# Reordering the three products of a down adapter, and giving each its own wait

### What does this kernel compute?

```python
def _fused_linear(x, W, qa, qb, scale, w):
    out = x @ W.T
    a = jnp.einsum('th,krh->tkr', x, qa)
    b = jnp.einsum('tkr,khr->tkh', a, qb)
    mix = jnp.einsum('tkh,tk->th', b, w)
    return out + scale[None, :] * mix

def expert(muW, gW, gqa, gqb, gs, uW, uqa, uqb, us, dW, dqa, dqb, ds, w):
    xe = x + w @ muW.T
    gate = jax.nn.silu(_fused_linear(xe, gW, gqa, gqb, gs, w))
    up = _fused_linear(xe, uW, uqa, uqb, us, w)
    return _fused_linear(gate * up, dW, dqa, dqb, ds, w)
```

### What does the change do?

The main high product runs first and waits for `hiA` and for the buffer `pad`; the tail product follows behind its two waits; the main low product is last, behind `loA`. The same three products are accumulated in the same bank.

```diff
                 pe.wait_ge(hiA[n.p], n.now)
-                pe.wait_ge(loA[n.p], n.now)
+                pe.wait_ge(ad_sum[1 - n.p], n.last)
+                product(pad, [(ADt[:, n.w, 0, :], Ahi[n.p])], last=False)
                 pe.wait_ge(thiC[n.p], n.now)
                 pe.wait_ge(tloC[n.p], n.now)
-                pe.wait_ge(ad_sum[1 - n.p], n.last)
-                product(pad, [(ADt[0:CW, n.w, 1, :], tail2[0:CW, :]),
-                              (ADt[:, n.w, 0, :], Ahi[n.p]), (ADt[:, n.w, 0, :], Alo[n.p])]).then_inc(ad_mm[n.p], 1)
+                product(pad, [(ADt[0:CW, n.w, 1, :], tail2[0:CW, :])], first=False, last=False)
+                pe.wait_ge(loA[n.p], n.now)
+                product(pad, [(ADt[:, n.w, 0, :], Alo[n.p])], first=False).then_inc(ad_mm[n.p], 1)
```

### What did one profiled run look like?

One profiled execution on the slowest core, in us unless ns is written; L12 is line 12 of the kernel. 1 busy time (PEld: TensorE's weight loads), 2 busy tenths in 40 slices (PEclk: granted clock), 3 DMA queues, 4 the chain that ended last, 5 costly groups with the idle time before them and its releaser, 6 DMA issues.

```text
span 949.4 us, 15097 instructions
## 1 busy us (share of the span) xinstructions
PE 892.0 (94%) x3748; PEld 685.3 (72%) x3748; DVE 736.8 (78%) x1026; ACT 591.7 (62%) x940; POOL 390.7 (41%) x325
## 2 busy tenths in 40 slices
PE   4898899879999999999999999999999999999996
PEld 3776666657777777777777777777777777777774
DVE  6699987567777777777777777787788778778784
ACT  3666665656666666666666666666666666666663
POOL 4676675333334333433343434443344344433221
PEclk9999999989999999999999999999999999999998
DMA  6300111532233223322332232223222322222233
GB/s 214 105 23 23 29 38 25 164 80 68 68 112 93 68 68 112 92 68 68 110 92 68 71 107 92 68 73 108 90 72 69 115 83 71 74 61 71 77 100 132
DMA packets 39791, 78.77 MB, mean 83 GB/s; under 512 B 4640, under 2 KB 6048, under 8 KB 39776
## 3 DMA queue, kind: packets, MB, share of 16 engines
q1 hardware_dynamic: 39200, 78.43, 27.7%
q10 hardware_dynamic: 576, 0.17, 0.1%
HBM read 70.06 MB, written 8.52 MB: 83 GB/s over the span
## 4 chain that ended last, share of the span: by engine, by line
PE 58%; issue 12%; DVE 12%; ACT 8%; POOL 6%; DMA 1%; DVEq 1%; SPq 1%; POOLq 0%; ACTq 0%
PE ps L326 58%; ACT arena_r L546 4%; DVE arena_f L954 2%; DVE arena_f L951 2%; ACT arena_f L546 1%; POOL arena_r L1057 1%; DVE arena_f L982 1%; POOL arena_f L1097 1%; POOL arena_r L1062 1%; DVE arena_f L973 1%; DVE arena_r L984 1%; DVE arena_r L924 1%; ACT L607 1%; ACT arena_f L581 1%; DVE arena_f L796 1%
## 5 line engine op out<-in xcount | busy, mean ns | idle before, releaser
L546 ACT ACTIVATE arena_r<-arena_f 64x512 fp32r<-64x512 f32 (+4 forms) x490 | 310.4, 636 | 192.2 <-DVE arena_f L973 97.7
L326 PE MATMUL ps<-h_split,arena_r 128*128 (+3 forms) x1056 | 275.3, 400 | 4.5 <-DVE h_split L789 2.8
L1097 POOL TENSOR_TENSOR arena_f<-arena_f 128x512 f32<-128x512 f32 x64 | 82.8, 1293 | 410.8 <-ACT arena_f L690 410.8
L326 PE MATMUL ps<-arena_r 128*128 128x512 f32 (+3 forms) x880 | 229.8, 399 | 9.8 <-ACT arena_r L546 5.2
L326 PEld LDWEIGHTS ps<-h_split,arena_r 128*128 128x128 f32 (+1 forms) x1056 | 196.0, 188 | 57.5 <-issue 7.6
L326 PE MATMUL ps<-h_split,W_even 128*128 (+3 forms) x768 | 203.1, 400 | 1.2 <-POOL W_even L1035 1.0
L326 PEld LDWEIGHTS ps<-arena_r 128*128 128x128 f32 (+3 forms) x880 | 163.1, 188 | 53.0 <-issue 7.7
L326 PEld LDWEIGHTS ps<-h_split,W_even 128*128 128x128 f32 (+1 forms) x768 | 142.5, 186 | 40.9 <-issue 4.5
L326 PE MATMUL ps<-arena_r,W_even 128*128 128x512 f32 (+4 forms) x640 | 166.3, 397 | 0.0
L326 PEld LDWEIGHTS ps<-arena_r,W_even 128*128 128x128 f32 (+4 forms) x640 | 119.2, 186 | 31.0
L1101 POOL TENSOR_TENSOR arena_f<-arena_f 128x512 f32<-128x512 f32 x64 | 112.4, 1755 | 44.6 <-ACT arena_f L721 44.6
(11 more groups left out here) (99 smaller groups left out, 848.2 us busy)
## 6 DMA issues: line engine op xcount, KB each, us to landing
arena_f<-soft_scratch SPq DMA_DIRECT2D x128, 256.0 KB, 3.4
arena_r<-packed_scratch SPq DMA_DIRECT2D x192, 48.0 KB
arena_f<-soft_scratch SPq DMA_DIRECT2D x64, 128.0 KB
raw<-in_raw SPq DMA_DIRECT2D x8, 996.0 KB, 5.0
y<-in_xT SPq DMA_DIRECT2D x8, 512.0 KB, 4.0
out_T<-y SPq DMA_DIRECT2D x8, 512.0 KB, 3.5
packed_scratch<-arena_r SPq DMA_DIRECT2D x24, 128.0 KB
scales<-in_scale SPq DMA_DIRECT2D x8, 368.0 KB, 4.3
```

Of the source, the lines that this page charges most:

```text
L326: mm = pe.matmul(out, lhsT, rhs, start=first and n == 0, stop=last and n == len(parts) - 1)
L546: return act.activation(out, in_, ACT.Copy)
L1097: pool.tensor_tensor(sC, sC, scl[cur.p], ALU.mult).then_inc(scC[cur.p], 1)
```

### How long did it take before?

| | before |
|---|---|
| median of 3 runs | 951.16 us (951.14 to 951.94) |
| profiled execution | 951.66 us |
| its span | 949.4 us |
| TensorE matmul busy | 892.0 us (94%) |
| VectorE busy | 736.8 us (78%) |
| ScalarE busy | 591.7 us (62%) |
| GpSimd busy | 390.7 us (41%) |
| mean granted TensorE clock | 0.988 |
| chain that ended last | TensorE 58%, issue 12%, VectorE 12%, ScalarE 8%, GpSimd 6% |

### What was expected?

The prediction took a loop of 11.41 us a unit through TensorE's down-adapter wait as the bound, with TensorE nearly the limit. Taking 10 us and 4 us off 951 gave 937, stated as 938 us, range 933 to 946.

### Faster or slower?

The changed kernel took 948.62 us, the median of 6 runs (948.07 to 950.0); the kernel before took 952.32 us in 6 runs of its own (951.14 to 955.39). That is outside the predicted range of 933 to 946 us, and about a quarter of the 14 us that the sum gave. In these two executions the clock has no part in the difference: the granted clock was 0.96 on average up to 204 us in both, and 1.00 (2.4 GHz) from there to 940 us. From one execution to the next it does differ: of 18 later runs of the kernel before, the one at a mean granted clock of 0.985 took 954.1 us and the one at 0.992 took 949.3 us.

A forecast was written before the change was run, and what follows sets the result against it.

The forecast's parts named there:

- the 14 us that the sum gave: Forecast gain at the down adapter: 10 us over about 51 units plus 4 us over 13 units, 951 to 937 us.
- Where the break in TensorE's pace lies, and what it costs: Down adapter: the tail product waits for five semaphores at once; the unit loses 0.12 + 0.08 = 0.20 us.
- The loop then has some slack, and TensorE sets the pace: After the change, the unit's 11.41 us loop through the down adapter's wait no longer limits; TensorE does.
- the 0.20 us a unit that the prediction summed over 51 units: Time saved at the down adapter in about 51 of the 64 units, 10 us together.
- After their inputs have landed, 0.58 us behind the last of them: Down adapter: high, tail and low products begin at 506.33, 506.57 and 506.81 us, all with inputs ready.
- The 13 long waits, 4 us together: Units where the low half ended TensorE's wait (15.5 us): 0.24 us and 0.07 us come off each.
- The strongest way to a slower kernel, three breaks in the weight loads: Three separate waits, two further breaks at 0.20 us each: 13 us more in all, 964 us; chance of slower 0.05.

### Why was the prediction wrong?

**The main cause.** The new order took TensorE's wait at the down adapter out of the loop, but VectorE's in-order queue was a second loop of nearly the same length, and it kept the unit at its old pace. In the changed kernel's trace VectorE works 9.16 us in a unit (four operations of 0.68 us, five of 0.69, one of 1.78 and one of 1.21) and stands three times 0.70 us for a ScalarE result between two operations of its own; with 0.14 us of small gaps that is the 11.40 us from one sum of the down adapter to the next, 507.58 to 518.98 us. The kernel before took 11.41 us. The rows in which VectorE waits, and its longest one with the GpSimd row ahead of it (timeline of the changed kernel: start us, duration us, engine; the bracket is the wait):

```profile
509.78 0.68 DVE L957 TENSOR_TENSOR arena_r<-arena_f,arena_r 64x512 fp32r<-64x512 f32 x1 [0.70 <-ACT arena_r L547]
...
510.44 1.29 POOL L1098 TENSOR_TENSOR arena_f<-arena_f 128x512 f32<-128x512 f32 x1 [5.98 <-ACT arena_f L691]
510.50 1.78 DVE L925 TENSOR_TENSOR arena_r<-arena_f,arena_r 64x512 fp32r<-64x512 f32 x1
...
512.31 0.69 DVE L927 TENSOR_TENSOR arena_r<-arena_f,arena_r 64x512 fp32r<-64x512 f32 x1
...
514.42 0.69 DVE L977 TENSOR_TENSOR arena_r<-arena_f,arena_r 48x512 fp32r<-48x512 f32 x1 [0.69 <-ACT arena_r L547]
...
516.53 0.69 DVE L985 TENSOR_TENSOR arena_r<-arena_f,arena_r 128x512 fp32r<-128x512 f32 x1 [0.70 <-ACT arena_r L547]
```

Runs showed it from both sides: with half of the addition into y left out, VectorE's loop is 0.53 us shorter, and the changed kernel took 938.62 us instead of 948.62; the kernel before took 950.79 us with the same half addition, beside 951.08 us without it.

**Where the break in TensorE's pace lies, and what it costs: right.** The prediction said that each unit loses 0.20 us at the down adapter, because five waits stand ahead of the first product, and that TensorE could follow on at once. With half of the addition into y left out of both kernels, the new order is worth 950.79 - 938.62 = 12.2 us, close to the forecast 14, and the three products then follow each other at 0.23 us.

**"The loop then has some slack, and TensorE sets the pace": the step that failed.** The prediction followed the loop from the low half through the products to ScalarE's copy and on into VectorE's sum, and took that sum to start as soon as the copy is there. It did not look at what stands ahead of the sum in VectorE's queue. In the kernel before, VectorE's weighting of the next adapters ended at 507.96 us, and the copy, which the prediction brought forward by 0.20 us, ended at 508.03. The slack was 0.07 us, and it stood in the timeline. In the changed kernel the copy ended at 507.22 and the sum began at 507.58, behind the weighting's end at 507.54. So the 0.20 us a unit that the prediction summed over 51 units came to 0.03 us in the fourth to sixth units of the experts, 11.40 to 11.36 us on average.

The Trainium skill states the rule behind this in "TensorE: Matmul & The Clock Gate", Architectural detail: the queues of ScalarE and VectorE are strict FIFO. The trace agrees, with those 0.36 us between a ready input and the sum's start. The Trainium skill's "Perfetto Trace Analysis", Identifying the Most-Contended Engine, says that TensorE's matmul busy share misleads, and that MFU and the busy share of the weight loads are to be read instead, with VectorE judged by its occupancy. In the profile of before the weight loads have 72%, VectorE 78% and the matmuls 94%: read in that way, VectorE stands first. The runs bear this out in part only. VectorE's queue was one of two limits, a lighter VectorE alone brought nothing (950.79 us), and with both loops shortened TensorE's products left a unit of 11.18 us, only 0.2 us below that of before.

**"After their inputs have landed, 0.58 us behind the last of them": not so.** The prediction had all three products begin behind their inputs, the last one by 0.58 us. This held TensorE to its old timetable and its inputs to theirs. In the trace TensorE ran ahead until it met the next input, ScalarE's last copy into the tail tile: that copy ended at 517.15 us, and the tail product began at 517.29, 0.40 us behind the high product instead of 0.23. This wait looked like the new limit and was not: with that copy moved ahead on ScalarE, the wait went and the kernel took 946.46 us, within 2.2 us of the changed kernel.

**The 13 long waits, 4 us together: largely given back.** In 13 units of the kernel before TensorE waited for the low half, 15.5 us in all, and the prediction took 4 us off these. Seven of them, 1.2 us each, come at the change of experts. The unit there gained 0.33 us in the trace, and the unit ahead of it lost 0.31 us, because TensorE arrived earlier at the new expert's last weight piece, which GpSimd makes at its old time. One line of TensorE's timeline in the changed kernel shows it; the same wait was 0.34 us in the kernel before:

```profile
455.77 1.66 PE L326 MATMUL ps<-h_split,arena_r 128*128 128x512 f32 x6 [0.68 <-POOL arena_r L1036]
```

**Where the gain that was left came from.** The two traces differ by 3.0 us in their spans. Measured by ScalarE's copies of the sum, the changed kernel gains 1.7 us over the second and third units of the experts, where TensorE's own pace holds for a while, and 0.8 us over the fourth to sixth units behind them. A further 0.4 us lie ahead of the first copy, 0.7 us in the last two units and behind them, and 0.2 us in the changes of experts. One late transfer of the scales took 0.7 us back; TensorE's wait for it, 0.4 us, is in this trace alone.

**The strongest way to a slower kernel, three breaks in the weight loads: no.** In the changed kernel with the half addition, where the inputs are in time inside an expert, the three products ran at 0.23 us each, with the waits still between them.

### What carries over to other kernels?

A loop through several engines has more than one closed path: before pricing a shorter one, find the next longest, and read it as the queue of each engine on the way, with the operations that stand ahead of the one that is released. The slack is the time from the end of the operation ahead to the arrival of the input; here it was 0.07 us, against a forecast gain of 0.20. Once one wait is shortened, read again which engine is idle and which is back to back: it takes two edits to move two loops of equal length, and either one alone shows almost nothing.

### What did the runs show of the hardware?

A product that had to wait for a semaphore cost more than the wait: in the kernel before, the product behind it followed at 0.31 to 0.32 us instead of 0.23, and the same 0.31 us stand behind the delayed tail product of the changed kernel (517.29 to 517.60 us). Waits that were already met, three of them between consecutive products, cost nothing that the trace shows.

One VectorE subtraction of 64x512 (L925 in the changed kernel) took 1.78 us, and the next one of the same shape 0.69 us, in each of the five kernels. It is the longest piece of VectorE's loop, and the traces say what goes with it. In 61 of its 64 units it starts 0.05 to 0.06 us behind a GpSimd operation of about 1.3 us (L1098) and takes 1.78 to 1.80 us. In the changed kernel it took 0.69 us at 179.86 us, with no GpSimd operation beside it, and 0.69 us at 204.46 us, where the GpSimd operation began 0.40 us behind it; the other four traces have the same two exceptions, with no GpSimd operation ahead of the subtraction. The third exception, 1.36 us in the changed kernel, began 0.49 us behind another GpSimd operation of 1.30 us. So about 1.1 us of VectorE's 9.16 us of work look like time spent held up by GpSimd. GpSimd beside it is not enough by itself: a multiplication of the same loop (L983), which has one input in `ps`, took 0.69 us also in the 48 units in which it began while GpSimd worked. No run moved the GpSimd operation, so this is read from the traces and not shown by an experiment; if it holds, that move would shorten VectorE's loop without leaving out any work.
